# Softmax's small tiles in PSUM, and GpSimd's bias adds one entry ahead by quarters

**Trace summary.** The page is one execution under the profiler, slowest core; times in us unless marked ns, Lnnn a source line. Parts: engine busy times, 40 slices in busy tenths (PEclk is TensorE's granted clock), DMA queues, the critical chain, the costliest instruction groups (busy, mean ns, idle before and its releaser), DMA issues.

```text
span 449.6 us, 7080 instructions
## 1 busy us (share of the span) xinstructions
PE 393.4 (88%) x2134; PEld 208.3 (46%) x2135; DVE 263.6 (59%) x443; ACT 211.7 (47%) x355; POOL 221.9 (49%) x205
## 2 busy tenths in 40 slices
PE   0879999999599999898699999888699999897794
PEld 0766666544244445454344544454344454442331
DVE  5754533477944365378934473479834475459785
ACT  1567864566334333565333524565343433562342
POOL 3360205339903990049905980069706995029522
PEclk9999999999999999999999999999999999998698
DMA  7999976316464343445463254446473244622256
GB/s 262 411 412 412 412 287 232 145 68 213 173 206 155 125 186 108 175 186 190 183 223 151 93 187 168 150 158 228 154 262 100 89 185 158 217 95 93 109 208 244
DMA packets 40942, 87.79 MB, mean 195 GB/s; under 512 B 4698, under 2 KB 5850, under 8 KB 38618
## 3 DMA queue, kind: packets, MB, share of 16 engines
q1 hardware_dynamic: 40922, 87.53, 53.3%
HBM read 53.67 MB, written 33.55 MB: 194 GB/s over the span
## 4 chain that ended last, share of the span: by engine, by line
PE 64%; issue 9%; DVE 9%; ACT 6%; DMA 5%; POOL 4%; SPq 1%; ACTq 1%; DVEq 0%
PE ps_m L810 21%; PE ps_pre L962 16%; PE ps_x_T L787 9%; PE ps_p_T L796 7%; DMA x_rows<-in_L_ffn_weight_dram 5%; PE ps_oscale L960 4%; POOL x_rows L435 4%; ACT scaled L544 3%; DVE x_rows L750 3%; DVE ps_pre L759 2%; PE ps_pre L810 2%; ACT x_T L466 1%; PE ps_pre L830 1%; PE ps_p_T L804 1%; PE ps_oscale L830 1%
## 5 line engine op out<-in xcount | busy, mean ns | idle before, releaser
L435 POOL TENSOR_TENSOR x_rows<-x_rows,bias_rows 128x512 f32<-128x512 f32 x128 | 162.5, 1301 | 42.8 <-PE ps_x_T L787 42.8
L759 DVE TENSOR_TENSOR ps_pre<-ps_pre,scaled 128x512 f32<-128x512 f32 x124 | 86.4, 697 | 142.0 <-ACT scaled L544 99.4
L962 PE MATMUL ps_pre<-m_rows,p_T 128*128 128x512 f32 x256 | 135.9, 612 | 22.5 <-DVE x_rows L750 22.2
L466 ACT ACTIVATE x_T<-ps_x_T 128x512 f32<-128x512 f32 x128 | 74.8, 596 | 130.5 <-PE ps_x_T L787 111.5
L402 POOL TENSOR_TENSOR g_full<-a_cols,in_scale_entry 128x512 f32<-128x512 f32 x32 | 42.5, 1331 | 149.4 <-DVE g_parts L621 147.9
L810 PE MATMUL ps_m<-sign_w_T,g_parts 128*128 128x512 f16 x448 | 103.7, 379 | 3.3 <-ACT scaled L544 3.3
L544 ACT ACTIVATE scaled<-ps_oscale 128x512 f32<-128x512 f32 x128 | 76.2, 596 | 31.3 <-PE ps_oscale L960 30.4
L787 PEld LDWEIGHTS ps_x_T<-ident,x_rows 128*128 128x128 f32 x512 | 60.5, 140 | 57.0 <-issue 49.9
L750 DVE TENSOR_TENSOR x_rows<-ps_pre,x_rows 128x512 f32<-128x512 f32 x124 | 83.7, 680 | 0.0
L787 PE MATMUL ps_x_T<-ident,x_rows 128*128 128x128 f32 x512 | 76.0, 275 | 0.5 <-issue 0.2
L810 PEld LDWEIGHTS ps_m<-sign_w_T,g_parts 128*128 128x128 f16 x448 | 42.4, 98 | 60.5 <-issue 17.4
(11 more groups left out here) (110 smaller groups left out, 208.7 us busy)
## 6 DMA issues: line engine op xcount, KB each, us to landing
x_rows<-in_x_dram SPq DMA_DIRECT2D x32, 1024.0 KB, 5.1
out_dram<-x_rows SPq DMA_DIRECT2D x31, 1024.0 KB, 4.2
x_rows<-in_L_ffn_weight_dram SPq DMA_DIRECT2D x16, 1024.0 KB, 11.3
a_cols<-in_L_cond_A_dram SPq DMA_DIRECT2D x1, 1024.0 KB, 6.0
m_rows<-in_L_cond_B_dram SPq DMA_DIRECT2D x1, 1024.0 KB, 8.3
bias_rows<-in_L_ffn_bias_dram SPq DMA_DIRECT2D x1, 1024.0 KB, 10.4
out_dram<-x_rows SPq DMA_DIRECT2D x4, 256.0 KB, 3.7
out_scale_stack<-p_T SPq DMA_DIRECT2D x9, 32.0 KB
```

Of the source, the lines that this page charges most:

```text
L435: nc.gpsimd.tensor_tensor(xs, xs, biasb[:, q * QW:(q + 1) * QW], ALU.add).then_inc(xbias_ok, 1)
L466: nc.scalar.activation(xT[:, u % XTB], psT[:, u % 2, :].rearrange("p (t n) -> p t n", t=T), ACT.Copy).then_inc(xT_ok, 1)
L759: V.tensor_tensor(to, pre, by, ALU.mult).then_inc(mul_done, 1)
L962: mm(psPre[:, bank(k, s)], pT[:, k.par, t, :], m[:, sl], start=True, stop=True).then_inc(pre_done, 1)
```

**Old kernel.**

| what | before |
|---|---|
| median of 3 runs | 453.09 us |
| the profiled execution: its own time / span | 451.34 us / 449.6 us |
| PE busy | 393.4 us (88%) |
| DVE busy | 263.6 us (59%) |
| ACT busy | 211.7 us (47%) |
| POOL busy | 221.9 us (49%) |
| mean granted clock of PE | 0.986 |
| chain of waits | PE 64%, issue 9%, DVE 9%, ACT 6%, DMA 5%, POOL 4% |
| POOL L435, bias add 128x512, x128 | 162.5 us busy, 1301 ns each, 42.8 us idle before, for PE L787 |
| DVE L621, split of g 128x512, x32 | 33.2 us busy, 1036 ns each, 0.0 idle before |
| DVE L750, add of x, x124 | 83.7 us busy, 680 ns each, 0.0 idle before |
| PE L962, product with m, x256 | 135.9 us busy, 22.5 us idle before, for DVE L750 |

**Computes.**

```python
h = (x @ B[ids]^T) @ A[ids]^T                  # rank 16, SCALING = 1
routing = softmax(h @ gate_w.T, axis=1)        # [tokens, 8]
in_scale = routing @ in_channel_scale
out_scale = routing @ out_channel_scale
out = x + (h * in_scale @ sign(weight).T) * out_scale + bias
```

**Change tried.** Four tiles of the softmax change place or are new. `ex` (exponentials) and `rd` (what is left of the routing after a part is taken off) move from SBUF to columns of the PSUM bank `ps_p_T` behind the folded tiles. The routing is written twice: `rt` stays in SBUF for the product with bx, and `rtp`, a second copy by a second multiplication, lies in PSUM and feeds the split into parts. The chain of the softmax has nine links in place of eight.

On GpSimd the bias is added one entry ahead: during an entry it goes to the x of the next one, a quarter of its columns (four adds) at a time, each quarter once its tiles have been transposed; the first entry's comes before the loop. The four products for g of the entry after next are issued in the order g 0, g 1, bias quarter 0, g 2, g 3, quarters 1 and 2, the adapter's weights, quarter 3. Before, g products lay after the adds of slots 1, 3, 5 and 7, and the weights after that of slot 9.

```diff
@@ -110,11 +110,9 @@
         adapter = sb("adapter", [1, NB], I32)
         isnew = sb("is_new", [1, NB], I32)
         mx = sb("logit_max", [P, T], F32)
-        ex = sb("exps", [P, T, E], F32)
         sm = sb("exp_sum", [P, T], F32)
         rs = sb("exp_sum_inv", [P, T], F32)
         rt = sb("routing", [P, T, E], F32)
-        rd = sb("routing_rest", [P, T, E], F32)
         rparts = sb("routing_parts", [P, T, PARTS, PARTS, E], BF16)
         pn = sb("p_rows", [P, T, R, E], F32)
 
@@ -135,6 +133,9 @@
         psM2 = [psM[:], psPre[:, NPRE - 1]]
         psB = [*psM2, psT[:, 0], psT[:, 1]]
         acc = psA[:, 0:T * BW].rearrange("p (t w) -> p t w", t=T)
+        spare = [psA[:, T * BW + i * T * E:T * BW + (i + 1) * T * E].rearrange("p (t e) -> p t e", t=T) for i in range(3)]
+        ex, rtp, rd = spare
         psR = psT[:, 0, 0:QW // 2].bitcast(BF16).rearrange("p (t n) -> p t n", t=T)
         psMax = psPre[:, 1, 0:P]
         psR0 = psOs[:, 0:QW // 2].bitcast(BF16).rearrange("p (t n) -> p t n", t=T)
@@ -422,28 +423,47 @@
                         pool.wait_ge(bc_ok, 2)
                         take_weights(a01[0], 0)
                         take_weights(a01[1], 1)
+            def add_bias(par, q):
+                for t in range(T):
+                    xs = xb[:, par, t, q * QW:(q + 1) * QW]
+                    nc.gpsimd.tensor_tensor(xs, xs, biasb[:, q * QW:(q + 1) * QW], ALU.add).then_inc(xbias_ok, 1)
             pool.wait_ge(bias_in, 16)
+            for q in range(Q):
+                pool.wait_ge(xtr_done, CQ * (q + 1))
+                add_bias(0, q)
 
             def body(k, ahead, ahead2):
                 if ahead2:
                     a = adapter_of(k.at(1, 2))
-                for s in range(UN):
-                    q, t = divmod(s, T)
-                    if s == 0:
-                        pool.wait_ge(xtr_done, k.at(UN, UN))
-                    xs = xb[:, k.par, t, q * QW:(q + 1) * QW]
-                    nc.gpsimd.tensor_tensor(xs, xs, biasb[:, q * QW:(q + 1) * QW], ALU.add).then_inc(xbias_ok, 1)
-                    if ahead2 and s == TAKE:
-
-
-                        pool.wait_ge(oscale_ok, k.at(UN, 2))
-                        take_weights(a, k.par)
-                    if ahead2 and s in GSLOT:
-                        grp = GSLOT[s]
-                        pool.wait_ge(glow_ok, k.at(Q, 2 * Q + grp - 1))
-                        if grp == 0:
-                            scale_for(a, k.at(1, 3), k.at(Q, 2 * Q))
-                        g_full(a, grp)
+                def next_g(grp):
+                    if not ahead2:
+                        return
+                    pool.wait_ge(glow_ok, k.at(Q, 2 * Q + grp - 1))
+                    if grp == 0:
+                        scale_for(a, k.at(1, 3), k.at(Q, 2 * Q))
+                    g_full(a, grp)
+                def next_bias(q):
+                    if not ahead:
+                        return
+                    pool.wait_ge(xtr_done, k.at(C, C + CQ * (q + 1)))
+                    add_bias(1 - k.par, q)
+                next_g(0)
+                next_g(1)
+                next_bias(0)
+                next_g(2)
+                next_g(3)
+                next_bias(1)
+                next_bias(2)
+                if ahead2:
+                    pool.wait_ge(oscale_ok, k.at(UN, 2))
+                    take_weights(a, k.par)
+                next_bias(3)
                 if not ahead:
                     pool.wait_ge(xbias_ok, k.at(UN, UN))
                     for q in range(Q):
@@ -677,7 +697,7 @@
                 V.tensor_copy(bc[:, n * HALF:(n + 1) * HALF, :, R:BW],
                               psM2[n].rearrange("p (c a e) -> p c a e", c=HALF, a=NA)).then_inc(bc_ok, 1)
 
-            CH = 8
+            CH = 9
 
             def softmax(b, op):
 
@@ -705,25 +725,27 @@
                     V.reciprocal(rs[:], sm[:]).then_inc(chain, 1)
                 if op == "routing":
                     after(3)
-                    V.tensor_tensor(rt[:], ex[:], rs[:].unsqueeze(2).broadcast_to([P, T, E]),
-                                    ALU.mult).then_inc(chain, 1)
+                    V.tensor_tensor(rt[:], ex[:], rs[:].unsqueeze(2).broadcast_to([P, T, E]), ALU.mult).then_inc(chain, 1)
+                    V.tensor_tensor(rtp[:], ex[:], rs[:].unsqueeze(2).broadcast_to([P, T, E]), ALU.mult).then_inc(chain, 1)
                 if op == "rows":
                     after(4)
                     V.tensor_tensor(pn[:], bx.unsqueeze(3).broadcast_to([P, T, R, E]),
                                     rt[:].unsqueeze(2).broadcast_to([P, T, R, E]), ALU.mult).then_inc(rp_ok, 1)
                 if op == "part 0":
-                    parts(0, rt).then_inc(chain, 1)
+                    after(5)
+                    parts(0, rtp).then_inc(chain, 1)
                 if op == "rest 0":
-                    after(5)
-                    V.tensor_tensor(rd[:], rt[:], rparts[:, :, 0, 0, :], ALU.subtract).then_inc(chain, 1)
+                    after(6)
+                    V.tensor_tensor(rd[:], rtp[:], rparts[:, :, 0, 0, :], ALU.subtract).then_inc(chain, 1)
                 if op == "part 1":
-                    after(6)
+                    after(7)
                     parts(1, rd).then_inc(chain, 1)
                 if op == "rest 1":
-                    after(7)
+                    after(8)
                     V.tensor_tensor(rd[:], rd[:], rparts[:, :, 1, 0, :], ALU.subtract).then_inc(chain, 1)
                 if op == "part 2":
-                    after(8)
+                    after(9)
                     parts(2, rd).then_inc(rp_ok, 1)
 
             for w in range(3, WT):
```

**Outcome.** The edit saved 4.1% of the run time.

The kernel now takes 435.19 us (median of 4 runs, 434.83 to 436.52) against 453.66 us for the kernel before beside it (452.38 to 455.74). The ratio is 0.9594, 95% interval 0.9551 to 0.9637. The profiled execution has a span of 432.9 us against 449.6, so 16.7 us less. The medians differ by 18.5 us: the profiled execution of the kernel before, 451.34 us, was quicker than each of its four timed ones, and the 1.8 us between the two figures can't be seen in the traces.

What follows compares the result with a forecast made beforehand. The prediction took TensorE to set the pace after the first entry, in places standing for VectorE. Its terms, 17 us for shorter operations plus 2 for the clock minus 3 for collisions, took 16 us off, giving 437 us, range 429 to 446.

Steps and rivals of the forecast that it cites:

- operations with all operands in SBUF are the ones that stretch: VectorE's small softmax operations beside GpSimd's bias adds: medians 0.64 to 0.98 us, while the product reading PSUM keeps 0.67 to 0.69.
- the gain falls in the four of seven batch entries whose successor keeps the adapter: TensorE's waits for VectorE's add fall where no product for m fills its time; 17 us come off there.
- The division of the 20.1 us of waits by four entries: TensorE's product for p, from 120 us on: 12 waits for VectorE's add, taken as 5.0 us in each of four entries.
- The first term of the sum: Softmax chain on VectorE, shortened by PSUM operands: 4.2 us saved in each of four entries, 17 us in all.
- the 2.6 to 5.9 us that the forecast gave: Saving per entry on the softmax chain: from 4.2 us by medians or 7.5 by the longest, down to 1.7.
- The 2 us for the clock: Last such stretch before the change runs two matmuls in 2.07 us against 1.02 elsewhere; 2 us should come back.
- The charge of 3 us for more collisions with the split of g: GpSimd's bias adds would meet VectorE's all-SBUF split of g more often, costing 3 us.
- GpSimd's order to save nothing: GpSimd's bias adds are off the path and stay off it; the sum holds no gain for their new order.
- The way to a slower kernel: New order delays bias adds until VectorE stands: 5 us in each of seven entries, less 16, gives 472 us; slower 0.03.

**Why the prediction was right.**

The forecast was 437 us, with a range of 429 to 446; the kernel takes 435.19 us. The main cause is that VectorE's small softmax operations no longer stand for GpSimd's bias adds: with the softmax's tiles moved to PSUM and nothing else changed, the kernel took 437.89 us against 456.5 us of the kernel before on the same chip, ratio 0.9625 (0.9574 to 0.9676), while the full change has 0.9594. That kernel has 14.8 of the 16.1 us that the full change gains in the entries' lengths. The mechanism and the place of the gain were right; that the sum came so close is in part luck, since a term too large and a charge of the wrong sign cancelled.

- That operations with all operands in SBUF are the ones that stretch was right. Beside bias adds, the subtraction of a routing part took 0.68 us with SBUF operands and 0.19 us with a PSUM operand at the same place of the entry. With the bias adds cut to one column of 512 and every tile in SBUF, it took 0.18 us in the median, 0.19 at most, and the kernel 432.94 us.
- That the gain falls in the four of seven batch entries whose successor keeps the adapter was right: 3.32, 3.38, 3.35 and 6.05 us, and 0.00 in each of the three others, which stay at 57.7 us. In those TensorE has a product for m, and its product for p waits nowhere for VectorE's add. The division of the 20.1 us of waits by four entries was loose: only one wait of the first entry lies behind 120 us, and each of the other three entries has 5.8 to 6.1 us, of which 1.1 to 1.2 us is a wait at its start that stayed.
- The first term of the sum, 4 x 4.2 = 17 us for the shorter operations, was too large. These operations (a quotient, three casts to 128x96 and two subtractions an entry) did cost what was said, 4.3 us in the 5th entry, but even in PSUM they take 1.5 us, with a second quotient, so 2.8 us came off, near the low end of the 2.6 to 5.9 us that the forecast gave. With the PSUM tiles alone three entries gained 2.92, 2.92 and 2.93 us. In the last of the four they became shorter by 4.4 us (5.9 to 1.5), yet the waits of TensorE's product for p fell by only 3.3 us (from 2.60 and 2.38 to 1.02 and 0.65). Together that is 12.1 us, where the forecast had 17.
- The 2 us for the clock were a little small: in the last of the four entries the granted clock was 0.77 from 402 to 422 us before and is 1.00 now, and TensorE's busy time for the same matmuls fell by 2.7 us, which with the 3.3 us of waits is its gain of 6.05.
- The charge of 3 us for more collisions with the split of g (VectorE's 128x512 subtraction that makes g_parts) had the wrong sign: the new order gave 1.3 us. The four splits in the 5th entry take 0.68, 0.68, 0.68 and 1.34 us after, where 0.68, 1.79, 0.95 and 1.75 us stood before, and the mean fell from 1036 to 784 ns. The first two lie in stretches in which GpSimd waits for them; the third is short although GpSimd adds bias beside it, and why stays open. With the PSUM tiles alone the mean stayed at 1061 ns, and the full change is ahead of that kernel by 0.40 to 0.46 us in each of three entries. Only the last split counts there: it took 1.75 us with the PSUM tiles alone and 1.34 in the full change, and the product's wait that follows was 0.87 and 0.46 us. So in the entries' lengths the sum is 12.1 + 2.7 + 1.3 = 16.1 us in place of 17 + 2 - 3 = 16. The span fell by 16.7 us in the traces, and the median time by 18.5.
- What the change leaves in these entries is also small. With the bias adds cut to one column and all tiles in SBUF they gained 4.19, 4.03, 4.20 and 6.27 us; the last split of g took 0.68 us there, not 1.34, a cast 0.20 to 0.21 us, not 0.26, and there is no second quotient (0.19 us).
- The prediction took GpSimd's order to save nothing. Beside the PSUM tiles that is nearly so (1.3 us), but not by itself: with the order alone the kernel took 445.52 us, ratio 0.9791. It ends the bias adds before the routing is split into its parts in the last of the four entries (6.27 us gained there), and still lays the last quarter over the split in the others (1.40, 1.40 and 0.19 us).
- The way to a slower kernel, bias adds that come too late for VectorE, didn't arise: VectorE's add of x shows no idle time before it, after as before.

**What to carry to other kernels.**

When a small VectorE operation shows a length that varies by a factor of three or more from one instance to the next, look at what GpSimd does beside it and at where its operands lie: one PSUM operand takes it out of the collision, and so does a GpSimd order that puts the long adds elsewhere, but the two gains don't add up (14.8 and 9.3 us alone, 16.1 together). Price it only in the stages where the bottleneck engine waits for VectorE: here the operations became shorter in all seven entries and four of them gained. A second copy of a small result (0.19 us) costs less than one collision (0.5 to 1 us).

**What the runs showed of the hardware.**

- A VectorE cast of 128x96 from SBUF to SBUF takes 0.20 to 0.21 us undisturbed and 0.71 us (median, up to 1.28) beside fills of GpSimd that only write SBUF; from PSUM it takes 0.25 to 0.26 us beside adds and alone. Operations with two SBUF inputs kept to 0.18 to 0.21 us in the median beside the same fills, and took 0.65 to 0.98 beside adds that read.
- VectorE pays more for the collisions than GpSimd: GpSimd's 128x512 add took 1301 ns in the mean before, 1314 after and 1303 with the PSUM tiles alone, while VectorE's small operations grew by a factor of three to five. GpSimd isn't quite free of them: eight adds in a row beside splits of g took 10.84 us (1.36 each), and four beside operations with PSUM operands 4.95 us (1.24 each).
- With waits of 2.60 and 2.38 us for VectorE within 8 us, TensorE's granted clock was 0.77 in the mean over 20 us, and pairs of matmuls took 2.07 us for 1.12. With waits of 1.02 and 0.65 us it stayed at 1.00, and so it did with waits of 0.88 and 1.50 us beside the fills. But waits of 0.89, 1.24 and 2.49 us within 9 us of the 5th entry of the kernel before left it at 1.00 too, so waits of this size don't settle by themselves whether the clock falls; what else it takes wasn't tested.
